# The second attention of a ViT tower: heads against heads of one token as 32x32 block matmuls

**Profiler page.** One profiled execution on the slowest core, in us unless ns is written; L12 is line 12 of the kernel. 1 busy time (PEld: TensorE's weight loads), 2 busy tenths in 40 slices (PEclk: granted clock), 3 DMA queues, 4 the chain that ended last, 5 costly groups with the idle time before them and its releaser, 6 DMA issues.

```text
span 134.0 us, 3170 instructions; the slowest of 8 cores (133.4 to 134.1 us)
## 1 busy us (share of the span) xinstructions
PE 123.9 (92%) x1229; PEld 109.8 (82%) x1229; DVE 71.5 (53%) x195; ACT 44.2 (33%) x122; POOL 30.5 (23%) x47
## 2 busy tenths in 40 slices
PE   6999688999999999799999899979999999999970
PEld 6997466899889998579889779748889899998960
DVE  0003472600573557558682857879758686651522
ACT  3001821365361114211000125264446356525310
POOL 8301300100100000141910810033144017226201
PEclk9999999999999999999999999999999999999997
DMA  3999999999999999999999741297000100000000
GB/s 67 231 252 280 333 302 311 325 324 323 317 329 329 306 268 218 242 270 407 326 276 314 290 179 37 84 301 306 27 0 18 53 2 5 0 0 5 0 0 22
DMA packets 7583, 25.72 MB, mean 192 GB/s; under 512 B 1365, under 2 KB 2601, under 8 KB 6289
## 3 DMA queue, kind: packets, MB, share of 16 engines
q1 hardware_dynamic: 7280, 25.25, 60.9%
q10 hardware_dynamic: 290, 0.28, 0.7%
HBM read 24.79 MB, written 0.07 MB: 186 GB/s over the span
## 4 chain that ended last, share of the span: by engine, by line
PE 76%; DVE 10%; issue 6%; POOL 3%; ACT 2%; POOLq 0%; DVEq 0%; ACTq 0%
PE f_bank L576 10%; PE f_bank L992 7%; PE f_bank L1017 7%; PE a_bank L563 4%; PE f_bank L722 4%; PE f_bank L563 4%; POOL rstd L484 3%; PE a_bank L745 3%; PE a_bank L686 3%; PE a_bank L968 3%; DVE h L1411 2%; PE s_bank L745 2%; PE a_bank L604 2%; PE s_bank L920 2%; PE f_bank L675 2%
## 5 line engine op out<-in xcount | busy, mean ns | idle before, releaser
L484 POOL TENSOR_TENSOR rstd<-var_eps,minus_half 72x1 f32<-72x1 f32 x14 | 8.4, 603 | 87.6 <-DVE var_eps L1304 79.1
L992 PE MATMUL f_bank<-x,w 128*128 128x72 f32 x128 | 21.5, 260 | 0.2 <-ACT x L1235 0.2
L992 PEld LDWEIGHTS f_bank<-x,w 128*128 128x128 f32 x128 | 19.0, 191 | 1.4 <-issue 0.8
L576 PE MATMUL f_bank<-zeros 128*128 128x128 f32 x118 | 17.9, 308 | 1.1 <-DVE zeros L1339 1.1
L576 PEld LDWEIGHTS f_bank<-zeros 128*128 128x128 f32 x118 | 16.5, 218 | 2.0 <-DVE zeros L1339 1.1
L1017 PE MATMUL f_bank<-w,hid 128*72 128x128 f32 x96 | 17.6, 274 | 0.0
L1247 ACT ACTIVATE hid<-f_bank,bias 128x72 f32<-128x72 f32 x32 | 10.2, 319 | 14.7 <-PE f_bank L992 14.5
L722 PE MATMUL f_bank<-xt,w 128*128 128x72 f32 x72 | 11.4, 258 | 0.0
L722 PEld LDWEIGHTS f_bank<-xt,w 128*128 128x128 f32 x72 | 10.2, 191 | 0.0
L1302 DVE BATCH_NORM_STATS2 stats<-a_bank 72x6 f32<-72x256 f32 x4 | 1.7, 428 | 15.9 <-PE a_bank L686 7.4
L1017 PEld LDWEIGHTS f_bank<-w,hid 128*72 128x72 f32 x96 | 10.1, 145 | 0.0
(11 more groups left out here) (241 smaller groups left out, 251.8 us busy)
## 6 DMA issues: line engine op xcount, KB each, us to landing
w<-in_weights SPq DMA_DIRECT2D x10, 1024.0 KB, 20.9
w<-in_weights SPq DMA_DIRECT2D x6, 768.0 KB, 22.2
w<-in_weights SPq DMA_DIRECT2D x8, 512.0 KB, 18.2
w<-in_weights SPq DMA_DIRECT2D x12, 256.0 KB, 16.5
w<-in_residuals SPq DMA_DIRECT2D x5, 288.0 KB
w<-w SPq DMA_DIRECT2D x18, 36.0 KB
scratch<-in_patches ACTq DMA_DIRECT2D x1, 216.0 KB, 5.2
kc<-in_constants SPq DMA_DIRECT2D x1, 211.0 KB, 10.0
```

Source lines behind the costliest of these rows:

```text
L484: nc.gpsimd.tensor_tensor(rstd[:, n:n + 1], var_eps[:, n:n + 1], minus_half[:], ALU.pow).then_inc(rstd_ready, 1)
L576: nc.tensor.matmul(o[:, 0:P], zeros[:], zeros[:], start=True, stop=True)
L992: product = nc.tensor.matmul(up_place(j), weight(f"e{e}_up", k, FF, slice(P * j, P * (j + 1))), x1[:, k], start=k == 0, stop=k == C - 1)
```

**Starting point.**

| what | value |
|---|---|
| time, median of 3 runs | 136.72 us (136.69 to 136.82) |
| the profiled execution's own time | 136.43 us |
| its span (slowest core) | 134.0 us |
| all cores' spans | 133.4 to 134.1 us, granted clock 0.993 to 1.0 |
| TensorE busy | 123.9 us, 92% of the span, 1229 matmul instructions |
| VectorE, ScalarE, GpSimd busy | 71.5, 44.2, 30.5 us |
| second attention, from its normalised input to the next layernorm's first instruction | 55.58 to 72.79 us |
| granted clock of TensorE in 56 to 72 us | 1.00 |
| DMA share in 56 to 72 us | 0.98 to 1.02 |

**Computes.**

```python
def _L1_attn_ref(x, Wq, bq, Wk, bk, Wv, bv, Wo, bo):
    N, S, E, H = (4, 1024, 256, 16)
    D = E // H                       # 16
    n, s, e = x.shape
    h, d = (H, D)
    scale = 1.0 / math.sqrt(d)
    def proj(W, b):
        y = jnp.einsum('nse,fe->nsf', x, W) + b
        return y.reshape(n, s, h, d).transpose(0, 2, 1, 3)
    Q, K, V = proj(Wq, bq), proj(Wk, bk), proj(Wv, bv)
    scores = jnp.einsum('nqhd,nkhd->nhqk', Q, K) * scale
    attn = jax.nn.softmax(scores, axis=-1)
    out = jnp.einsum('nhql,nlhd->nqhd', attn, V)
    return jnp.einsum('nse,fe->nsf', out.reshape(n, s, e), Wo) + bo

h = h + _L1_attn_ref(_layernorm(h, axis=-1), ...)
```

**Modification.** The tokens are laid on 128 partitions as four groups of 32, each with 18 tokens and 14 rows of zeros (`x_pad`, zeroed by GpSimd at the start). q, k and v are projected once, each by two matmuls. VectorE's `transpose` turns every 32x32 block: q and k go from token rows to rows of head dimensions, their columns ordered in pairs of tokens (16 heads x 2 tokens = 32 columns a pair, 9 pairs a group). One matmul of 16 rows, 32 columns and 32 moving columns gives the 32x32 scores of a pair of tokens: 36 of them. Scores between different tokens of a pair are dropped by masks from the constants (the multiplications by `K_OWN`, the exponential's bias of -1000 from `K_OTHER`). v is transposed twice, the exponentials once, then 72 matmuls of 32 rows, 32 columns and 16 moving columns multiply them, in two turns of 36 with a wait between; column 17 of a v row is one (`padded_heads`), which gives the sum of the exponentials. VectorE transposes the result back, divides, TensorE transposes it into feature rows, and the output projection is as before. GpSimd has no part in this stage any more, `mix_at` (184 KB) is not loaded, and the counts of zero matmuls are set anew. Removed lines are marked by ... only; they stand in the kernel above.

```diff
@@ WARM, ROWS, weight pieces @@
-WARM = {"load": 11, "part0": 5, "part1": 3, "norm0": 1, "y": 4, "norm1": 9, "norm2": 9, "norm3": 6, "scores": 1, "heads": 5, "rest": 1, "back": 2,
+WARM = {"load": 11, "part0": 5, "part1": 3, "norm0": 1, "y": 4, "norm1": 9, "norm2": 9, "norm3": 4, "probs": 4, "heads": 5, "back": 2,
-    pieces += [("l1_qkv", C * 3 * D), ("mix_at", MIX_COLUMNS), ("l1_out", C * D)]
+    pieces += [("l1_qkv", C * 3 * D), ("l1_out", C * D)]
...
+            heads_bank = [a_bank[0][:, 0:D], f_bank[1][:, 0:D]]
+            for j in range(2):
+                add_bias(heads_bank[j], "l1_qk_b", slice(D * j, D * (j + 1)))
+            add_bias(f_bank[2][:], "l1_v_b")
+            for n in range(BANK // P):
+                nc.tensor.matmul(flat_out[:, P * n:P * (n + 1)], first_row[:], first_row[:], start=True, stop=True)
             pe.wait_ge(residual_ready, 4)
             stay_warm(f_bank[0], "norm3")
             norm_transposed()
             wait_weight("l1_qkv")
             t.more(norm_t_ready, C)
...
+            for j in range(2):
+                project(heads_bank[j], x_pad, "l1_qkv", 3 * D, slice(D * j, D * (j + 1)), start=False).then_inc(heads_full, 1)
+            v_heads = f_bank[2][:].rearrange("p (g e) -> p g e", e=BLOCK)[:, :, 0:HD]
+            for k in range(C):
+                last = nc.tensor.matmul(v_heads, x_pad[:, k], weight("l1_qkv", k, 3 * D, slice(2 * D, 3 * D)
+                                                                     ).rearrange("p (g d) -> p g d", d=HD),
+                                        start=False, stop=k == C - 1)
             last.then_inc(heads_full, 1)
...
+            pe.wait_ge(heads_t, 2)
+            for n in range(PAIRS):
+                for r in range(GROUPS):
+                    dims = slice(BLOCK * r, BLOCK * r + HD)
+                    last = nc.tensor.matmul(pair_scores[quadrant(r), quadrant(n)], q_t[dims, quadrant(n)],
+                                            k_t[dims, quadrant(n)], start=True, stop=True)
+            last.then_inc(heads_scored, 1)
             add_bias(total, "l1_out_b")
             add_residual(total, h[:])
...
+            stay_warm(f_bank[0], "probs")
+            pe.wait_ge(heads_t, 4)
+            for turn in range(2):
+                if turn:
+                    pe.wait_ge(heads_summed, 1)
+                for n in range(PAIRS):
+                    for r in range(GROUPS):
+                        half = (r + turn) % 2
+                        places = flat_out[quadrant(2 * (r // 2) + half), 0:HALF * TOK].rearrange("p (h t) -> p h t", t=TOK)
+                        at = SPAN * (r % 2) + 2 * n
+                        probs_t_pair = p_t[quadrant(r), BLOCK * n + HEADS * half:BLOCK * n + HEADS * (half + 1)]
+                        last = nc.tensor.matmul(places[:, :, at:at + 2], v_pairs[quadrant(r), quadrant(n)],
+                                                probs_t_pair.rearrange("p (h t) -> p h t", t=2), start=True, stop=True)
+                last.then_inc(heads_summed, 1)
+            stay_warm(f_bank[0], "heads")
             pe.wait_ge(heads_out, 1)
...
+            for c in range(C):
+                nc.tensor.transpose([a_bank[1], a_bank[0]][c][:, 0:P], o_heads[:, P * c:P * (c + 1)],
+                                    ident(slice(0, P), P)).then_inc(out_t_full, 1)
+            stay_warm(f_bank[0], "back")
             wait_weight("l1_out")
...
+            pe.wait_ge(out_t_ready, C)
             project(total, xt, "l1_out", D, slice(0, D), start=False).then_inc(sum_full, 1)
             stay_warm(f_bank[0], "norm4")
@@ ACT @@
+            t.more(norm_t_full)
+            act_e.wait_ge(x_pad_zero, 1)
+            a.activation(spread(x_pad[:, 0]), a_bank[1][:, 0:T].rearrange("p (b t) -> p b t", t=SPAN), ACT.Copy
+                         ).then_inc(norm_t_ready, 1)
+            t.more(norm_t_full)
+            act_e.wait_ge(heads_in, 1)
+            for b in range(2):
+                a.activation(p_exp[:, :, :, b], shifted, ACT.Exp, scale=HD ** -0.5, bias=kc[:, K_OTHER + b:K_OTHER + b + 1]
+                             ).then_inc(heads_exp, 1)
+            act_e.wait_ge(out_t_full, 1)
+            a.activation(xt[:, 0].rearrange("p (b t) -> p b t", t=SPAN), spread(a_bank[1][:, 0:P]), ACT.Copy
+                         ).then_inc(out_t_ready, 1)
@@ DVE @@
+            dve.wait_ge(x_pad_zero, 1)
+            v.tensor_copy(spread(x_pad[:, 1]), a_bank[3][:, 0:T].rearrange("p (b t) -> p b t", t=SPAN)).then_inc(norm_t_ready, 1)
+            def by_pairs(o):
+                return o.rearrange("p (n h t) -> p h n t", h=HEADS, t=2)
+            def doubled(o):
+                return o.rearrange("p (h d) -> p h d", d=HD).unsqueeze(2).to_broadcast([P, HEADS, 2, HD])
+            for n, (bank, t_heads) in enumerate(((a_bank[0], q_t), (f_bank[1], k_t))):
+                dve.wait_ge(heads_full, n + 1)
+                v.transpose(by_pairs(t_heads), doubled(bank[:, 0:D])).then_inc(heads_t, 1)
             dve.wait_ge(heads_full, 3)
...
+            step(v.transpose(by_pairs(v_t), f_bank[2][:].rearrange("p (h n t) -> p h n t", h=HEADS, t=2)))
+            dve.wait_ge(heads_scored, 1)
+            s4 = pair_scores.rearrange("p (n h t) -> p n h t", h=HEADS, t=2)
+            step(v.tensor_scalar(even_scores, s4[:, :, :, 0], kc[:, K_OWN:K_OWN + 1], None, ALU.mult))
+            step(v.scalar_tensor_tensor(shifted, s4[:, :, :, 1], kc[:, K_OWN + 1:K_OWN + 2], even_scores, ALU.mult, ALU.add))
+            step(v.tensor_reduce(row_max, shifted, AX.X, ALU.max))
+            v.tensor_tensor(shifted, shifted, row_max.unsqueeze(2).to_broadcast([P, PAIRS, HEADS]), ALU.subtract
+                            ).then_inc(heads_in, 1)
+            v.transpose(v_pairs, v_t[:, 0:PAIRS * BLOCK]).then_inc(heads_t, 1)
             dve.wait_ge(heads_exp, 2)
...
+            v.transpose(p_t, p_exp.rearrange("p n h t -> p (n h t)")).then_inc(heads_t, 1)
+            dve.wait_ge(heads_summed, 2)
+            step(v.transpose(o_rows, flat_out.rearrange("p (s j) -> p j s", j=HEADS)))
+            step(v.reciprocal(o_sum, o_rows[:, :, HD]))
+            v.tensor_tensor(o_heads.rearrange("p (j d) -> p j d", d=HD), o_rows[:, :, 0:HD],
+                            o_sum.unsqueeze(2).to_broadcast([P, HEADS, HD]), ALU.mult).then_inc(heads_out, 1)
+            dve.wait_ge(out_t_full, 2)
+            v.tensor_copy(xt[:, 1].rearrange("p (b t) -> p b t", t=SPAN), spread(a_bank[0][:, 0:P])).then_inc(out_t_ready, 1)
@@ host @@
+def padded_heads(b):
+    ones = np.ones((HEADS, 1), np.float32)
+    return np.concatenate([b.reshape(HEADS, HD), ones, 0 * ones.repeat(BLOCK - HD - 1, 1)], axis=1).reshape(-1)
```

More of the change, by code:

```diff
@@ L38 @@
 PADDED = TOK + ROW
+BLOCK = 32
 HC = P // HD
@@ L72, in bias_columns @@
     return out, at
-ROWS = {"tok_b2": D, "l0_qkv_b": 3 * D, "l0_out_b": D, "l0_b2": D, "l1_qkv_b": 3 * D, "l1_out_b": D,
+ROWS = {"tok_b2": D, "l0_qkv_b": 3 * D, "l0_out_b": D, "l0_b2": D, "l1_qk_b": 2 * D, "l1_v_b": HEADS * BLOCK, "l1_out_b": D,
         "gate_b": EXPERTS}
@@ L109, in weight_pieces @@
     return source, place, at, held
+GROUPS = P // BLOCK
+SPAN = T // GROUPS
+PAIRS = SPAN // 2
 HALF = HEADS // 2
[L115 to L125, removed]
 K_IDENT = 0
@@ L132 @@
 K_FIRST = K_IMAGE + IMG
-K_ROLE = K_FIRST + ROUTED
-K_GROUP = K_ROLE + HEADS // 4
-K_SHAPE = K_GROUP + GROUP
+K_OWN = K_FIRST + ROUTED
+K_OTHER = K_OWN + 2
+K_SHAPE = K_OTHER + 2
 def shape_constants():
@@ L148, in shape_constants @@
     k[:, K_IMAGE:K_FIRST] = p[:, None] // TOK == np.arange(IMG)[None]
-    k[:, K_FIRST:K_ROLE] = np.arange(ROUTED)[None] != 0
-    k[:, K_ROLE:K_GROUP] = p[:, None] // REST % (HEADS // 4) == np.arange(HEADS // 4)[None]
-    k[:, K_GROUP:K_SHAPE] = p[:, None] % GROUP == np.arange(GROUP)[None]
-    return k
[L155 to L166, removed]
+    k[:, K_FIRST:K_OWN] = np.arange(ROUTED)[None] != 0
+    own = p[:, None] % 2 == np.arange(2)[None]
+    k[:, K_OWN:K_OTHER] = own
+    k[:, K_OTHER:K_SHAPE] = np.where(own, 0, -1000)
+    return k
 def build_tower(nc, patches, weights, biases, rows, residuals, router, gate, be2, constants, out):
@@ L242, in build_tower @@
         taken[0] = 0
[L243 to L254, removed]
+        q_t, k_t, v_t = (part(P, HEADS * BLOCK) for _ in range(3))
+        v_pairs, p_t = (part(P, PAIRS * BLOCK) for _ in range(2))
+        p_exp = part(P, PAIRS, HEADS, 2)
+        even_scores, shifted = (part(P, PAIRS, HEADS) for _ in range(2))
+        row_max = part(P, PAIRS)
+        o_rows = part(P, HEADS, BLOCK)
+        o_sum = part(P, HEADS)
+        o_heads = part(P, D)
+        x_pad = sb("x_pad", [P, C, P])
         taken[0] = 0
@@ L299, in build_tower @@
         v_copies = late_part(IMG, D, partitions=STACK * TOK)
-        k_sb = late_part(HEADS, HD, partitions=P)
-        v_sb = late_part(HD, HEADS, partitions=P)
         qt = sb("qt", [P, EXPERTS, C, PADDED])
@@ L337, in build_tower @@
```

(142 more changed lines are left out.)

**Predicted.** The second attention was taken as a serial chain of 17.2 us that everything later waits for; its repriced steps end at about 70.8 instead of 72.77 us, 1.9 us earlier, giving 134.7 us (132.9 to 136.8).

**After the run.** The edit cost 1.8% of the run time.

| | before | changed |
|---|---|---|
| time, median | 136.70 us (136.43 to 136.82) | 139.74 us (137.94 to 139.84) |
| ratio, 95% interval | | 1.0177 (1.0144 to 1.0210) |
| span of the profiled execution, slowest core | 134.1 us | 137.6 us (core 6) |
| its other cores | 133.4 to 134.0 us | 131.6 to 134.5 us |
| scaling of z to the next layernorm's first instruction | 17.2 us on every core | 20.5 us on core 6, 15.9 to 17.7 us on the others |

The account below looks back on a forecast made before the run.

Parts of the forecast that it names:

- the value product: In the second attention: its 144 instructions take 3.6 us and the wait between the turns 0.1 us, ending at 67.6 us.
- GpSimd's free time does not lie on the path.: Second attention: GpSimd's freed time, like the 184 KB less of weights, is off the serial chain; no size given.
- What the change does to this stretch comes out of the end nearly one for one.: From normalised input to output projection, 17.2 us: everything later waits for it, so the 1.9 us saved there shortens the kernel.
- The price of the small matmuls, 25 ns an instruction.: Scores and value product: 25 ns estimated between neighbours of 20 and 33 ns; 72 instructions 1.8 us, 144 instructions 3.6 us.
- The transpositions, priced as other passes of their size.: VectorE's turning of q, k and the probabilities, and back: 0.69 us for 512 elements, about 0.45 us for 288.
- The passes of 144 elements: Four VectorE passes between scores and value product, 0.30 us each, 1.3 us with their gaps.
- The way to the other side that was named: 216 small instructions at 50 ns or more, or a lower clock; at 50 ns 140.2 us; chance of slower 0.15.

**Why the prediction was wrong.**

**The main cause.** Forecast was 134.7 us (132.9 to 136.8), faster; measured 139.74 us, slower. The step that failed first is the value product. The forecast lets TensorE go through its 144 small instructions in 3.6 us, with 0.1 us of waiting between the turns; its sum has no term for the supply of instructions, and a lower clock was named only as a possible way to a slower kernel. In fact the change makes TensorE run through its instructions faster than they are supplied while the weights stream in. It uses 256 of its records in 4.4 us, where the kernel before took 7.7 us for the 256 records of the same count. The load of the next 16 KB starts only 3.8 to 4.8 us behind the entry into a block, with the DMA engines fully busy with weights, and from its start to the next matmul it is 2.3 to 2.6 us more. So every core stalls for 1.70 to 2.54 us inside the value product, and behind the stall the granted clock is at half, for 3.4 us on three cores and 6.8 us on the other five.

With the addition late and the weight stream paused for a long time over this point, the same instructions had no stall, the clock stayed at 1.00 through the stage, and it took 12.9 us on all cores, against 17.2 us before the change. (The whole kernel took 144.2 us then, as later copies waited behind the late weights: one took 12.84 us to land.) In the changed kernel it took 15.9 to 17.7 us on the seven cores where z was not delayed: the 12.9, the stall, and 1.2 to 2.3 us more, which go with the low clock. On the time: with GpSimd's addition put late, the kernel took 138.8 us; with a short pause of the stream as well 134.2; and with the late addition and 80 trivial instructions added at the start instead of the pause, so that the block boundary falls elsewhere, 135.7, against 136.9 of the kernel before in the same sessions.

**"GpSimd's free time does not lie on the path."** This step failed too, and is the second cause. Freed of its products, GpSimd starts its bias addition (2.33 us) at once. Where that starts ahead of VectorE's scaling of z, by 0.13 us on the slowest core, z takes 2.29 us instead of 0.28, and after the idle time this leaves on TensorE the q projection took 2.04 instead of 1.10 us, in a stretch with a granted clock of 0.57. On that core the stage took 20.5 us and the span was 137.6 us, where the other cores had 131.6 to 134.5. With the residual rows requested earlier, all eight cores showed it (2.28 to 2.29 us) and the time was 141.2 us. Whether a core meets it hangs on when its residual rows land, and the slowest of eight cores sets the time. The Trainium skill, SBUF — State Buffer, section SBUF: two separate sides, describes a port pair shared by GpSimd and by VectorE instructions in a two-port mode or with two inputs from SBUF; it is an exclusive lock and not a split of bandwidth, kept for a whole instruction by the one that starts first. The traces agree as far as z goes: with the addition 0.13 us ahead, z ends 0.1 us behind the addition; with the addition 0.13 us behind (core 1 of the same execution), z takes 0.28 us. That the addition is blocked in its turn does not show (2.36 us there, 2.33 to 2.36 elsewhere). How much of the 3 us it is in the changed kernel was not separated from the stall: putting the addition late alone gave 138.8 us, with an interval that overlaps that of the changed kernel.

**"What the change does to this stretch comes out of the end nearly one for one."** This held. From the next layernorm to the end it is 61.3 to 61.4 us on all eight cores, before and after.

**The price of the small matmuls, 25 ns an instruction.** Mis-sized, by two: 72 instructions of the scores take 0.83 us and 144 of the value product 1.66 us with the wait between the turns, 11 to 12 ns each. The neighbours it was taken from had 128 rows of weights. 216 instructions cost 2.5 us and not 5.4, and the stage without stall is 12.9 us instead of the 15.3 forecast. The error pointed to a still faster kernel, and it is this very speed that empties the instruction block. An estimate: the block that runs out has 117 of the small instructions; at the 25 ns priced it would have lasted 1.6 us longer, and of the stall 0.1 to 1.0 us would have been left.

**The transpositions, priced as other passes of their size.** Right: 0.72 us for 512 elements (0.69 priced), 0.47 to 0.49 for 288 (0.45). The passes of 144 elements took 0.30 to 0.37 us (0.30 priced).

**The way to the other side that was named** was 50 ns an instruction, by weight loads and issue that do not overlap, or a clock that falls. The clock did fall, but mainly behind a stall that was not foreseen. The 50 ns did not come: the instructions are not slow (11 to 12 ns), they are missing for a time.

**Not settled.** On three cores of the run with the short pause, and on four of those of the run with 80 instructions more, the stage took 13.8 to 14.0 us without a stall in it; the clock was at half for 3.4 us on each of them. What decides between cores is open. The start of an instruction load varies too: in the kernel before it came 1.3 to 1.8 us behind the entry into the corresponding block although the weights streamed, if the block begins at the same count there, which nothing shows. Whether the wait is really shorter there, and why, is open. Open is also the share of each cause in single executions, since stall length and landing times vary from run to run.

**What to carry to other kernels.**

Many tiny matmuls are cheap in busy time and dear in instructions: count how fast the engine passes 256 records, and compare it with the time that an instruction load takes while the DMA queues are full (here 6.3 to 7.2 us from entering a block to the first matmul of the next; an estimated 3 to 4 us with the queues empty, from a start within 0.7 to 1.4 us and 2.3 to 2.6 us behind it). A wait put down to "issue" at the same record on all cores, which moved when unrelated instructions were added, was such a load here. And when an engine is relieved of work, look what it will do instead and whose port that takes: an addition off the critical path, started 0.13 us too early, cost 2 us on it.

**What the runs showed of the hardware that was not expected.**

- The time from entering a block of TensorE instructions to the start of the next block's load was 3.8 to 4.8 us in the changed kernel, with the weights streaming (3.2 to 5.2 with the addition late), and 0.7 to 1.4 us with the stream paused (all eight cores). Where TensorE was waiting, it went on 2.3 to 2.7 us after that start, and 2.3 to 2.9 us in the kernel with 80 instructions more.
- Adding 80 instructions made the kernel with the late addition faster by 3.1 us (138.8 to 135.7 us).
- A float32 matmul instruction with weights of 16 rows and 32 columns and 32 moving columns, or 32 rows, 32 columns and 16 moving columns, took 10 to 12 ns when its rows went round four groups of the array in turn.
- VectorE's transposition of 32x32 blocks out of PSUM with a strided, doubled source ran at 1.4 ns an element of a partition (0.72 us for 512), as elementwise passes do.
